# Attention on 8 cores: quartered weight loads, three value buffers, a later reciprocal, seven q/k weight slots

**Trace summary.** The page is one execution under the profiler, slowest core; times in us unless marked ns, Lnnn a source line. Parts: engine busy times, 40 slices in busy tenths (PEclk is TensorE's granted clock), DMA queues, the critical chain, the costliest instruction groups (busy, mean ns, idle before and its releaser), DMA issues.

```text
span 2733.3 us, 47134 instructions; the slowest of 8 cores (2715.9 to 2733.3 us)
## 1 busy us (share of the span) xinstructions
PE 2620.7 (96%) x15328; PEld 1138.1 (42%) x15328; DVE 1533.6 (56%) x2278; ACT 1300.7 (48%) x1891; POOL 405.6 (15%) x615
## 2 busy tenths in 40 slices
PE   6999999999999879999997999899999999999998
PEld 3444444444444334333343333333444444444443
DVE  2088567567566446574746665574446346346344
ACT  5252452452451235677872558895252352342340
POOL 2120010010010133222223322221000000000000
PEclk9999999999999999999999999999999999999999
DMA  9986775775675553544255551435743453453641
GB/s 174 194 285 158 195 211 126 195 209 127 188 177 131 165 142 121 164 138 112 98 159 145 158 168 56 129 114 177 212 154 94 138 162 97 142 158 92 205 146 39
DMA packets 244075, 413.87 MB, mean 151 GB/s; under 512 B 113968, under 2 KB 118096, under 8 KB 236672
## 3 DMA queue, kind: packets, MB, share of 16 engines
q1 hardware_dynamic: 201200, 276.90, 35.2%
q0 software_dynamic: 42640, 133.95, 19.0%
HBM read 328.46 MB, written 92.54 MB: 154 GB/s over the span
## 4 chain that ended last, share of the span: by engine, by line
PE 85%; DMA 7%; DVE 4%; issue 2%; ACT 2%; POOL 1%; SPq 0%; DVEq 0%; ACTq 0%; POOLq 0%
PE pw L476 22%; PE pw L717 15%; PE pw L996 15%; PE pw L1343 12%; PE pw L1432 5%; PE pw L1460 5%; PE pw L1045 2%; PE pw L1017 2%; PE pw L1341 2%; PE pw L677 2%; ACT ae L1554 1%; PE pw L1482 1%; DMA den<-arcp 1%; DMA aden<-au 1%; PE pw L1474 1%
## 5 line engine op out<-in xcount | busy, mean ns | idle before, releaser
L1554 ACT ACTIVATE ae<-pw,anegc 128x1024 bf16<-128x1024 f32 (+1 forms) x576 | 595.6, 1066 | 297.6 <-PE pw L1432 176.6
L996 PE MATMUL pw<-f3lnt,f3wfc 128*128 128x512 bf16 x2048 | 444.6, 379 | 0.9 <-DMA f3wfc<-wfcb 0.9
L717 PE MATMUL pw<-f1lnt,f1ring 128*128 128x512 bf16 x1648 | 357.2, 379 | 0.0
L1067 ACT ACTIVATE f3r<-pw 128x512 f32<-128x512 f32 x256 | 152.9, 597 | 356.3 <-PE pw L996 356.0
L996 PEld LDWEIGHTS pw<-f3lnt,f3wfc 128*128 128x128 bf16 x2048 | 200.2, 98 | 242.7 <-issue 1.6
L746 ACT ACTIVATE f1r<-pw 128x512 f32<-128x512 f32 x256 | 153.0, 598 | 275.0 <-PE pw L717 246.7
L1343 PE MATMUL pw<-alnt,awqk 128*64 128x512 bf16 x1792 | 240.2, 386 | 16.3 <-DVE aq L1621 10.0
L717 PEld LDWEIGHTS pw<-f1lnt,f1ring 128*128 128x128 bf16 x1648 | 161.2, 98 | 194.2
L1432 PE MATMUL pw<-aq,ak 64*128 64x512 bf16 (+3 forms) x1280 | 218.5, 356 | 11.8 <-ACT ae L1554 9.3
L1460 PE MATMUL pw<-ae,av 128*64 128x512 bf16 (+3 forms) x1280 | 216.2, 368 | 0.2 <-ACT ae L1554 0.2
L1674 DVE TENSOR_TENSOR aes<-ae 128x1024 bf16<-128x1024 bf16 x192 | 141.7, 738 | 111.0 <-ACT ae L1554 110.0
(11 more groups left out here) (164 smaller groups left out, 3366.2 us busy)
## 6 DMA issues: line engine op xcount, KB each, us to landing
f3wfc<-wfcb SPq DMA_DIRECT2D x112, 512.0 KB, 4.6
f1ring<-wfcb SPq DMA_DIRECT2D x192, 256.0 KB, 6.6
x<-f1xr POOLq DMA_DIRECT2D x32, 512.0 KB, 7.7
awqk<-wqb SPq DMA_DIRECT2D x64, 256.0 KB, 2.9
awqk<-wkb SPq DMA_DIRECT2D x64, 256.0 KB, 2.8
awb<-wvb SPq DMA_DIRECT2D x16, 1024.0 KB, 6.5
ax<-x SPq DMA_DIRECT2D x32, 512.0 KB, 4.5
arb<-den POOLq DMA_DIRECT2D x128, 128.0 KB, 3.3
```

The lines of the kernel that those rows point to most:

```text
L717: x = pe.matmul(PB[fk % 4], w, lnt1(i)[:, dk * TOK:(dk + 1) * TOK], start=dk == 0, stop=dk == 7)
L996: x = pe.matmul(PB[fk % 4], w, t["lnt"][:, dk * TOK:(dk + 1) * TOK], start=dk == 0, stop=dk == 7)
L1067: a.activation(t["r"][n % 2][:], PB[fk % 4], AF.Relu).then_inc(f["h_relu"], 1)
L1554: a.activation(c3(ae[n % NE], 2)[:, :, u0:512], c3(PW[n % 2], 2)[:, :, u0:512], AF.Exp, bias=a_negc[w % 2][:, p:p + 1], scale=0.125).then_ ...
```

**Old kernel.**

| what | value |
|---|---|
| median of 3 runs | 2737.6 us (2735.94 to 3196.06) |
| the profiled execution: time, span | 2734.9 us, 2733.3 us |
| spans of the 8 cores | 2715.9 to 2733.3 us |
| PE busy | 2620.7 us, 96% |
| DVE, ACT, POOL busy | 56%, 48%, 15% |
| scores, values: TensorE lines L1432, L1460 | 218.5 us, 216.2 us |
| fill products, L1343 (q and k, then v and o) | 240.2 us, then 126.6 and 126.5 us |
| ACT exponential, L1554 | 595.6 us |
| landing of a 256 KB awqk load, of a 1 MB awb load | 2.8 to 2.9 us, 6.5 us |

**Computes.**

```python
x = x + 0.5 * ffn(layernorm(x))
x = x + attn(layernorm(x))
x = x + 0.5 * ffn(layernorm(x))

def attn(inputs):
    q = einsum('bsd,hde->bhse', inputs, W_q) + b_q      # k, v alike
    scores = einsum('bhse,bhte->bhst', q, k) / sqrt(64)
    attn = softmax(where(causal, scores, -inf))
    wv = einsum('bhst,bhte->bshe', attn, v).reshape(B, S, 1024)
    return wv @ W_o.T + b_o
# ffn: squared relu of x @ W_fc.T, times W_proj.T, then a count of spikes over 5 steps
```

**Change tried.** The q/k weights get seven slots in the first projection (four of them in the second tile's token buffer, which is therefore loaded after group 13) and three after it. A 1 MB weight load is issued as four quarters, spread over steps by a schedule worked out from the steps' estimated times. The values have three buffers of their own and the denominators one. The reciprocal of a pair is issued one or two steps later, by tile; in the first tile of each batch element at the third step after its pair's last (beyond the lag) instead of the second. The loads of residual blocks are at 3 to 5 steps after a normalization instead of 5, ahead of other work of that step, and the first three of them at steps 8, 12 and 16 instead of ahead of all steps.

```diff
...
 TILE_OF = [_w for _w in range(NT) for _ in range(steps_of(_w))]
-RECIP_AT = {min(_l + LAG + (4 if TILE_OF[min(_l + LAG, NSTEP - 1)] % TB else 2), NSTEP): _u for _u, _l in enumerate(LAST_OF)}
+RECIP_AT = {min(_l + LAG + (3, 6, 5, 5)[TILE_OF[min(_l + LAG, NSTEP - 1)] % TB], NSTEP): _u for _u, _l in enumerate(LAST_OF)}
...
 NORM_AT = {_x[1]: _n for _n, _p in enumerate(SIDE) for _x in _p if _x[0] == "norm"}
+X_AT = {_m: _n + (3, 4, 5, 5)[TILE_OF[_n] % TB] for _m, _n in NORM_AT.items()}
...
 WBIG_AT[NT, "o"] = WBIG_AT[NT - 1, "o"]
+QK_SLOT = [_s % 7 if _s < 16 else _s % 3 for _s in range(16 * NT)]
+QK_NTH = [QK_SLOT[:_s + 1].count(QK_SLOT[_s]) for _s in range(16 * NT)]
+QK_AFTER = {}
+for _s in range(7, 16 * NT):
+    QK_AFTER.setdefault(max(_r for _r in range(_s) if QK_SLOT[_r] == QK_SLOT[_s]), []).append(_s)
...
+def first_use(s):
+    w, what = next(k for k, v in WBIG_AT.items() if k != (NT, "o") and s - v in (0, 1))
+    if what == "o":
+        return ONO[4 * (w - 1 if w < NT - 1 else NT - 3), s - WBIG_AT[w, what]]
+    return GNO[w, what, 0, s - WBIG_AT[w, what]]
+def big_steps(s):
+    frm = WBIG[s - 3][2]
+    frm = END_OF[frm] + 1 if frm >= G0[0] else 0
+    by = END_OF[first_use(s) - 1]
+    us = STEP_US[TILE_OF[min(frm, NSTEP - 1)]]
+    gap = max(0.0, min(4.5 / us, (by - 12 / us - frm) / 4))
+    return [min(frm + int(k * gap), max(frm, by)) for k in range(4)]
+STEP_US = (3.3, 2.05, 1.46, 1.25, 3.8, 2.05, 1.27, 1.1)
+BIG_AT = {}
+for _s in range(3, NBIG):
+    for _q, _n in enumerate(big_steps(_s)):
+        BIG_AT.setdefault(_n, []).append((_s, _q))
...
         alnt = [sb(ph, f"alnt{i}", [128, 8 * TOK], BF16) for i in range(2)]
-        awqk = [sb(ph, f"awqk{i}", [128, 1024], BF16) for i in range(3)]
+        awqk = [sb(ph, f"awqk{i}", [128, 1024], BF16)[:] for i in range(3)]
+        awqk += [alnt[1][:, i * 1024:(i + 1) * 1024] for i in range(4)]
...
         abeff = sb(ph, "abeff", [128, D], F32)
-        au = [sb(ph, f"au{i}", [128, 1024], F32) for i in range(2)]
+        au = [sb(ph, f"au{i}", [128, 512], F32) for i in range(3)]
+        az = sb(ph, "az", [128, 512], F32)
...
         "rcp_out", "rb_in0", "rb_in1", "att", "x_in0", "x_in1", "x_in2", "x_out0", "x_out1", "x_out2", "xn_out", "xn2_out")}
-    wqk_in = [sem(f"a_wqk_in{i}") for i in range(3)]
+    wqk_in = [sem(f"a_wqk_in{i}") for i in range(3)] + x0_in + [xs_in]
...
         src = d_wqb if s % 2 == 0 else d_wkb
-        sp.dma_start(out=awqk[s % 3][:], in_=src[(s % 16) // 2]).then_inc(wqk_in[s % 3], 16)
-    def wbig_load(sp, s):
+        sp.dma_start(out=awqk[QK_SLOT[s]], in_=src[(s % 16) // 2]).then_inc(wqk_in[QK_SLOT[s]], 16)
+    def wbig_load(sp, s, q):
         name, hf, _ = WBIG[s]
-        sp.dma_start(out=awb[s % 3][:], in_=(d_wob if name == "wo" else d_wvb)[hf]).then_inc(wb_in[s % 3], 16)
+        sp.dma_start(out=awb[s % 3][:, 1024 * q:1024 * q + 1024],
+                     in_=(d_wob if name == "wo" else d_wvb)[hf][:, 1024 * q:1024 * q + 1024]).then_inc(wb_in[s % 3], 16)
...
         sp.wait_ge(wcast_out, 256)
-        for t in range(2):
-            for i in range(2):
-                sp.wait_ge(xn1_out[i], 32 * (t + 1))
-            for j in range(4):
-                alnt_part(sp, t, j)
-            for s in (0, 1, 2) if t == 0 else ():
-                wqk_load(sp, s)
+        for i in range(2):
+            sp.wait_ge(xn1_out[i], 64)
+        for j in range(4):
+            alnt_part(sp, 0, j)
+        for s in range(7):
+            wqk_load(sp, s)
...
                 sp.wait_ge(FS[0]["s_used"], MADE - 4)
-            wbig_load(sp, s)
+            for q in range(4):
+                wbig_load(sp, s, q)
...
                     pe.wait_ge(AS[f"lnt_in{t % 2}"], 64 * (t // 2 + 1))
-                pe.wait_ge(wqk_in[s % 3], 16 * (s // 3 + 1))
+                pe.wait_ge(wqk_in[QK_SLOT[s]], 16 * (QK_NTH[s] + (0, 0, 0, 1, 1, 1, 2)[QK_SLOT[s]]))
                 for dk in range(8):
-                    x = product(ps, awqk[s % 3][:, dk * 128:(dk + 1) * 128], alnt[t % 2][:, dk * TOK:(dk + 1) * TOK],
+                    x = product(ps, awqk[QK_SLOT[s]][:, dk * 128:(dk + 1) * 128], alnt[t % 2][:, dk * TOK:(dk + 1) * TOK],
...
                 if a == 0:
-                    pe.wait_ge(wb_in[s % 3], 16 * (s // 3 + 1))
+                    pe.wait_ge(wb_in[s % 3], 64 * (s // 3 + 1))
...
                 if a % 4 == 0:
-                    pe.wait_ge(wb_in[s % 3], 16 * (s // 3 + 1))
+                    pe.wait_ge(wb_in[s % 3], 64 * (s // 3 + 1))
...
                 s = WBIG_AT[w, kind] + b
-                pe.wait_ge(wb_in[s % 3], 16 * (s // 3 + 1))
+                pe.wait_ge(wb_in[s % 3], 64 * (s // 3 + 1))
...
             v.wait_ge(AS["av_done"], LAST_OF[n] + 1)
-            if n >= 2:
-                v.wait_ge(AS["att"], n - 1)
-            v.tensor_copy(au[n % 2][:, 0:512], PB[4]).then_inc(AS["u_out"], 1)
+            if n >= 3:
+                v.wait_ge(AS["att"], n - 2)
+            v.tensor_copy(au[n % 3][:], PB[4]).then_inc(AS["u_out"], 1)
...
                 v.wait_ge(AS["es_used"], PAIRS[LAST_OF[n]])
-            v.tensor_copy(au[n % 2][:, 512:1024], PB[5]).then_inc(AS["z_out"], 1)
+            if n:
+                v.wait_ge(AS["den_in"], 32 * n)
+            v.tensor_copy(az[:], PB[5]).then_inc(AS["z_out"], 1)
...
             g.wait_ge(AS[f"rb_in{n % 2}"], 32 * (n // 2 + 1))
-            g.tensor_tensor(att_of(w)[:, p * TOK:(p + 1) * TOK], au[n % 2][:, 0:512], arb[n % 2][:], OP.mult
+            g.tensor_tensor(att_of(w)[:, p * TOK:(p + 1) * TOK], au[n % 3][:], arb[n % 2][:], OP.mult
...
                 g.dma_start(out=a_den[n % 2][64 * hh:64 * hh + 64, :],
-                            in_=au[n % 2][64 * hh:64 * hh + 1, 512:1024].rearrange("o (p c) -> o p c", c=8)
+                            in_=az[64 * hh:64 * hh + 1, :].rearrange("o (p c) -> o p c", c=8)
...
-        nb = 3
...
-            nonlocal nb
...
             if GROUPS[i][1] in "qk":
-                s = QK_BEFORE[i] + 3
-                if s < 16 * NT:
+                for s in QK_AFTER.get(QK_BEFORE[i], ()):
                     wqk_load(sp, s)
-            while nb < len(WBIG) and WBIG[nb - 3][2] <= i:
-                wbig_load(sp, nb)
-                nb += 1
...
             after(i)
+            if i == 13:
+                for j in range(4):
+                    alnt_part(sp, 1, j)
...
             sp.wait_ge(xn1_out[b], 8 * NBLK)
-        for n in range(3):
-            x_load(n)
...
                 n = STEP0[w] + s
+                if n in (8, 12, 16):
+                    x_load(n // 4 - 2)
+                for m in range(max(0, 4 * w - 8), 4 * w):
+                    if X_AT.get(m) == n:
+                        x_load(m + 3)
...
                     lnt_load(sp, 0, d_xn2, f3["lnt"], FS[1]["lnt_in"][0])
+                for b, q in BIG_AT.get(n, ()):
+                    wbig_load(sp, b, q)
...
                     stored += 1
-                for m in range(max(0, 4 * w - 8), 4 * w):
-                    if NORM_AT.get(m) == n - 5:
-                        x_load(m + 3)
...
         for m in range(NBLK - 12, NBLK - 4):
-            if NORM_AT.get(m, NSTEP) + 5 >= NSTEP:
+            if X_AT.get(m, NSTEP) >= NSTEP:
```

**Effect.** The edit hardly moved the run time (+0.32%).

The changed kernel takes 2747.2 us (median of 11 runs, 2743.41 to 3032.38), the kernel before, timed beside it, 2741.46 us (median of 11). The ratio is 1.0032 with a 95% interval of 1.0021 to 1.0042: slower by 0.2 to 0.4%, some 9 us. The forecast was 2707 us, a gain of 30.

A forecast was written before the change was run, and what follows sets the result against it. The prediction took TensorE, busy 96% of the span, to bound the kernel. Its terms, 9 (weights) + 10 (denominators) + 7 (residual block) + 4 (clock) = 30 us, gave 2707 us, range 2685 to 2730.

The forecast's parts named there:

- Seven q/k slots, 9 us won: Attention part: with seven groups for a load to land instead of three, 9 of TensorE's 11.6 us q/k weight waits go.
- The later reciprocal, the third value buffer and smaller loads: Attention part: these three changes remove 10 of the 14.8 us TensorE waits for aq and anm, behind VectorE's denominator wait.
- Small transfers no longer meet a whole 1 MB load: Attention part: quartered weight loads were to help shorten VectorE's denominator wait; counted within the 10 us, no size of its own.
- The residual block's load, 7 us: Start of the second batch element: loading up to two steps earlier wins 7 us of TensorE's 12.1 us wait for ax.
- The clock, 4 us: Attention part: fewer idle gaps in TensorE raise its granted clock and give back perhaps 4 us.
- The rival that I named: Tile boundaries: late second-tile transposes and last weight quarters each cost TensorE some 10 us, ending at 2745 us; no chance given.

**Why the prediction was wrong.**

The main cause of the slower time is two parts of the change that cost more than the others won: the reciprocals issued later, 13.1 us, and the weight loads in spread quarters, 12.8 us (each by undoing it alone; both undone gave 24.3 us). The attention part took 982.1 us before and 989.7 us after, as the mean of 8 cores; with both undone, and the rest of the change left in, it took 965.4 us. Below, tiles 0 and 4 are the first tiles of the two batch elements.

1. *Seven q/k slots, 9 us won.* Right in mechanism and nearly in size. The first projection went from 55.9 to 48.3 us and tile 0 gained another 4.0 us in its first eight steps. TensorE's waits for q/k weights in these two stages fell from 10.3 to 2.5 us (means of 8 cores). But 3.4 us of such waits came up in tile 5, where there were none before; with whole weight loads 0.9 us of them were left. No run took the slots apart from the later transposes of the second tile.

2. *The later reciprocal, the third value buffer and smaller loads take away 10 of the 14.8 us that TensorE waited behind VectorE.* This step failed, and with the opposite sign: TensorE's waits for VectorE in the attention part rose from 45.1 to 53.0 us (means of 8 cores). I read the 27.3 us that VectorE stood at the reciprocal as a matter of asking too early. It was one leg of a ring: reciprocal, out to DRAM, back broadcast, then GpSimd starts the next pair's transfer, then the next reciprocal. Moving the reciprocal behind the next pair's copy moved GpSimd's start of that pair's transfer from 0.9 to 6.0 us after the copy in tile 4 and from 1.6 to 4.4 us in tile 0. VectorE then stood 8.0 us at the copy itself, and TensorE 8.85 us behind it. In tile 0 one step became 10.6 us longer. In tile 4 TensorE also waited for GpSimd's product, which the later reciprocal delays: 3.6 us (mean of 8 cores), where it had not waited before. With the reciprocals put back alone, that became 1.0 us, tile 0 went from 85.7 to 79.2 us and tile 4 from 99.8 to 90.3, though VectorE's waits for the denominators grew from 59.8 to 67.8 us. That the copy now has one buffer is a minor part: a second one won 6.0 us, hardly more than the noise, and only moved the wait to the reciprocal. What the third value buffer did by itself, no run shows.

3. *Small transfers no longer meet a whole 1 MB load.* Also wrong in sign. A quarter takes 5.6 us to land, the whole took 6.5, so spreading four quarters keeps weights on their way for longer: 306 us of the span, against 160 us before and 165 us with whole loads (means of 8 cores). In that time 46 of the 128 denominators' transfers met such a load, against 18 before and 21 with whole loads. Those that met one landed in 4.4 us, the others in 2.7 us. With whole loads the denominators' transfers in tiles 4 and 5 landed in 3.6 and 3.7 us instead of 4.2. The Trainium skill, page "DMA: Bandwidth & Descriptors", section "Queues, rings and completion order", says that each DMA engine takes turns between the queues that have work for it, a packet at a time. The longer landings of GpSimd's transfers beside SyncE's quarters agree with that, though no run shows the turns themselves. For the highest bandwidth, the same page's section "Rules for kernel authors" advises transfers of 1 MiB or more. Here cutting and spreading together cost 12.8 us; issued at once, the quarters cost 7.6 us over whole loads, with an error of some 3 us, so how much is the size of the pieces and how much their spreading stays open.

4. *The residual block's load, 7 us.* The mechanism was right, the size too small: VectorE's wait for such a load, 12.5 to 15.9 us by core before, is gone on every core, also with both causes above undone, and the step where TensorE had waited 12.1 us behind it became 13.9 us shorter. Much of it was given back within four steps (5.5 and 4.9 us), where VectorE now waited 7.2 and 8.6 us for denominators' transfers that took 7.5 to 8.0 us to land.

5. *The clock, 4 us.* Nothing came of it in sum: the cores' mean granted clock was 0.986 to 0.990 of full speed before and 0.985 to 0.990 after. What was won at one place was lost at another (means of 8 cores). In the first projection the grant rose from 0.94 to 0.97 and TensorE's busy time fell by 2.1 us. In tile 4 the grant while TensorE was busy fell from 0.97 to 0.93 and its busy time rose by 3.1 us; with the reciprocals put back it was 0.96.

The rival that I named, transposes and last quarters too late at the tile boundaries, is not what happened: on no core does TensorE wait for either in the attention part. That its 2745 us lies close to the measured time is luck. The range of 2685 to 2730 us left the result out because two of the terms, the denominators and the smaller loads, had the wrong sign, and I had not asked who waits behind the moved instruction.

**What to carry to other kernels.**

Before an instruction is moved later to end a wait, follow who waits for its result on the other in-order engines: if that engine also starts the next transfer, the move delays the very DMA that is waited for. Look at the distance from "data ready" to "transfer issued" before and after, to see whether the order changed, and at the waits of the engine that bounds the kernel, to see what it costs. The sum of the other engine's waits can mislead: here, with the reciprocals put back, it grew by 8.0 us while the attention part got 13.1 us shorter. A load that is cut and spread is on its way for longer in sum; count the small transfers that meet it, and measure their landing, before calling it gentler. When a change has many parts and moves little, undo them one at a time and sum stages over all cores.

**What the runs showed of the hardware.**

- A 256 KB piece of a weight load took 5.3 to 5.7 us to land where pieces were spread and 5.9 us where four were issued in a row; the whole 1 MB took 6.5 to 7.3 us (medians on the slowest core of each run).
- Denominator transfers of 2 KB landed in 1.6 us when undisturbed. Those that met a large weight load took 4.4 to 4.7 us on average in the kernel before, the changed one, the one with whole loads and the one with the quarters at once, and the others 2.5 to 2.7 us. They took 7.5 to 8.0 us where they met weights, transposes and a residual block, with two broadcasts just ahead of them.
- Part of a loss can be the clock: in tile 4 of the changed kernel the same matmuls were busy 82.1 us instead of 79.0 (means of 8 cores), at a granted clock of 0.93 instead of 0.97 of full speed while TensorE was busy. Over the whole tile, idle time included, the mean grant was 0.92 in both.
